# Two attention steps' value matmuls put into one tick, in an attention and FFN kernel on 8 cores

## The diff under test

A step's values get the tick that its following step would have, where the step has an even index in its pair and isn't the pair's last. `IN_PAIR` is the index of each step in its pair. The rest of the schedule (the limit of two steps in a tick, HOLD, and all that other engines derive from the tick of a pair's last values) is as before.

```diff
 LAG, HOLD = {1: 3, 3: 6}, {1: 4, 3: 7}
 V_TICK, VALUES = [], {}
+IN_PAIR = [_i for _c in range(16) for _p in range(8) for _i in range(STEPS[_c] // 8)]
 for _n, _s in enumerate(STEP):
-    _t = TICK[_n] + LAG[PACE[_s[0]]]
+
+    _t = TICK[_n if IN_PAIR[_n] % 2 or _s[5] else _n + 1] + LAG[PACE[_s[0]]]
     if _n > 0:
         _t = max(_t, V_TICK[-1] + (HOLD[PACE[_s[0]]] if _s[4] else 0))
     while len(VALUES.get(_t, [])) >= 2:
```

## What the kernel has to compute

```python
xn = layernorm(x)                                 # x: 16 x 2048 x 1024
a = xn + global_attn(rmsnorm(xn))                 # causal, keys and values by a latent of 256
s = a + local_attn(rmsnorm(a))                    # causal, window of 256
g = silu(proj(gelu(fc(xn))))                      # fc, proj: weights rounded to 8 bits, plus LoRA
out = x + s * g
# in each attention, H = 16 heads of 64, 4 heads of keys and values:
scores = einsum('bhqd,bhkd->bhqk', q, k) / sqrt(64)
probs = softmax(where(mask, scores, -1e30))
o = einsum('bhqk,bhkd->bhqd', probs, v) @ wo
```

## Baseline

| what | us |
|---|---|
| median of 3 runs | 3043.67 |
| lowest, highest of them | 2807.1, 3077.52 |
| the profiled execution | 2804.35 |
| its span on the slowest core | 2802.8 |
| TensorE matmul, busy | 2399.3 (86%) |
| ScalarE, busy | 1337.6 (48%) |
| VectorE, busy | 1214.4 (43%) |
| GpSimd, busy | 623.3 (22%) |

### One profiled run, no edit

How to read it: one execution, slowest core, us unless ns; L and a number is a source line. 1 busy time by engine, 2 the same in 40 slices (tenths; PEclk the granted TensorE clock), 3 DMA queues, 4 the chain that set the end, 5 groups by cost and what they waited for, 6 DMA issues and landing times.

```text
span 2802.8 us, 44667 instructions; the slowest of 8 cores (2785.3 to 2802.8 us)
## 1 busy us (share of the span) xinstructions
PE 2399.3 (86%) x14618; PEld 1028.0 (37%) x14768; DVE 1214.4 (43%) x1798; ACT 1337.6 (48%) x1883; POOL 623.3 (22%) x1001
## 2 busy tenths in 40 slices
PE   1568888887788888898888988779999999999997
PEld 1223333233232223344443433334444444444443
DVE  6676574666775644356555655310211201102102
ACT  2145677674456667755665555563123132132230
POOL 5021110001111100444665554650000000000000
PEclk9778999999799999888999988879999999999999
DMA  6121233433434441251332322547211211212111
GB/s 187 69 80 63 74 114 107 136 122 116 154 106 133 130 116 35 91 147 69 107 106 81 117 91 76 165 135 254 76 36 56 81 40 61 72 34 75 38 38 53
DMA packets 121135, 268.89 MB, mean 96 GB/s; under 512 B 21504, under 2 KB 26624, under 8 KB 120912
## 3 DMA queue, kind: packets, MB, share of 16 engines
q1 hardware_dynamic: 105472, 214.10, 23.3%
q0 software_dynamic: 14384, 47.72, 5.7%
q10 hardware_dynamic: 1056, 4.19, 0.4%
HBM read 191.52 MB, written 78.64 MB: 96 GB/s over the span
## 4 chain that ended last, share of the span: by engine, by line
PE 66%; DVE 11%; issue 11%; ACT 6%; DMA 4%; POOL 1%; DVEq 1%; SPq 0%; ACTq 0%; POOLq 0%
PE ps L880 16%; PE ps L893 16%; PE ps L836 6%; PE ps L656 6%; PE ps L711 6%; PE ps L819 6%; PE ps L846 5%; ACT arena L913 3%; DMA arena<-W_proj 2%; PE ps L680 1%; DVE arena L1182 1%; ACT arena L923 1%; PE ps L642 1%; DVE arena L1120 1%; PE ps L788 1%
## 5 line engine op out<-in xcount | busy, mean ns | idle before, releaser
L913 ACT ACTIVATE arena<-ps 128x1024 bf16<-128x1024 f32 (+2 forms) x768 | 736.7, 973 | 495.3 <-PE ps L819 492.4
L1364 POOL TENSOR_SCALAR_AFFINE_SELECT arena<-arena 128x256 bf16<-128x256 bf16 x512 | 243.8, 485 | 1188.6 <-ACT arena L913 1187.2
L880 PE MATMUL ps<-arena 128*128 128x512 bf16 x2048 | 443.3, 379 | 1.8 <-DVE arena L1244 1.8
L893 PE MATMUL ps<-arena 128*128 128x512 bf16 x2048 | 443.3, 379 | 0.0
L819 PE MATMUL ps<-arena 64*128 64x512 bf16 (+2 forms) x1984 | 305.6, 342 | 118.7 <-ACT arena L913 109.3
L1338 DVE SCALAR_TENSOR_TENSOR arena<-ps,arena 128x512 f32<-128x512 f32 x64 | 44.3, 692 | 718.6 <-PE ps L893 718.6
L836 PE MATMUL ps<-arena 128*64 128x512 bf16 (+2 forms) x1984 | 320.2, 358 | 22.9 <-DVE arena L1159 16.5
L711 PE MATMUL ps<-arena 128*128 128x512 bf16 x946 | 283.8, 414 | 40.3 <-DVE arena L1224 17.9
L846 PE MATMUL ps<-arena 128*64 128x512 bf16 (+3 forms) x1664 | 306.7, 377 | 0.0
L656 PE MATMUL ps<-arena 128*128 128x512 bf16 x952 | 271.9, 401 | 32.0 <-DVE arena L1244 14.8
L1041 ACT ACTIVATE arena<-ps,arena 128x512 bf16<-128x512 f32 x256 | 175.2, 687 | 250.9 <-PE ps L880 250.8
(11 more groups left out here) (119 smaller groups left out, 2388.5 us busy)
## 6 DMA issues: line engine op xcount, KB each, us to landing
arena<-W_fc SPq DMA_DIRECT2D x64, 512.0 KB, 3.9
arena<-W_proj SPq DMA_DIRECT2D x64, 512.0 KB, 5.0
arena<-x SPq DMA_DIRECT2D x32, 512.0 KB, 4.4
wqT<-arena SPq DMA_DIRECT2D x64, 256.0 KB, 2.2
arena<-x POOLq DMA_DIRECT2D x32, 512.0 KB, 4.5
out<-arena POOLq DMA_DIRECT2D x32, 512.0 KB, 5.3
arena<-xnT SPq DMA_DIRECT2D x15, 1024.0 KB, 5.6
xnd<-arena SPq DMA_DIRECT2D x32, 256.0 KB, 2.0
```

Of the source, the lines that this page charges most:

```text
L880: i = t.matmul(bank(fk % 4), wfcT[:, fk, k, :], fx[sp % 2][:, :, k, :], start=(k == 0), stop=(k == 7))
L893: i = t.matmul(bank(4 + n % 4), h2[:, fk, 128 * tci:128 * (tci + 1)], wpjT[:, 4 * half:4 * half + 4, fk // 8, fk % 8, :], start=(fk == 0), ...
L913: s_.activation(ptb[n % N_PT][:, :, q0:q1], ps[:, 1024 * j:1024 * (j + 1)].rearrange("p (h q) -> p h q", h=2)[:, :, q0:q1], AF.Exp, scale= ...
L1364: i = p.affine_select(out=ap, in_=ap, pattern=[[0, 2], [1, 128]], compare_op=ALU.is_ge, fill=0.0, base=0, channel_multiplier=-1)
```

## A guess before measuring

TensorE was taken to bound the changed units; 96 merges at 0.1 us give about 10 us, about 8 after waits, so 2807.1 us becomes 2799 us, range 2778 to 2822, no change by the 2% bound (chance 0.94).

## Measured

About level: a run takes 0.19% more time than it did.

The change took 2807.98 us (median of 12 runs) where the kernel before took 2804.28 us (median of 12). The ratio is 1.0019, with a 95% interval of 1.0010 to 1.0028: slower by about 5 us. The forecast, 8 us faster, had the sign wrong.

A forecast was written before the change was run, and what follows sets the result against it.

The forecast's parts named there:

- What bounds the changed units, TensorE at about 1.2 us a tick: In unit 3, one TensorE tick takes 1.19 us with no wait, against 1.02 us for the step's exponential.
- About 0.1 us saved by a merge, the change from spare work to values: On TensorE, each merge saves one change from spare work to values, about 0.1 us.
- 96 merges: Two merges per pair in units of 11 steps, four in units of 15, over 8 pairs and two sequences.
- "About 8 us" left of the saving: Whole kernel: about 10 us saved, less what falls where TensorE waits anyway, leaves about 8 us, 0.3%.
- The strongest rival, scores waiting longer for ScalarE: Scores behind merged values queue at ScalarE; 0.25 us more exposed per merge costs 24 us, about 2821 us; no separate chance.
- The ticks of a pair's last values stay, and so does the rest of the program: Outside the merges the schedule was to stay as before, with no matmul removed; no cost was counted there.

The follow-up runs named there:

- the second execution of before: The kernel before, run again with no edit: ratio 0.9997 (0.9986 to 1.0007) to the kernel before.

## Review

### Why the prediction was wrong

A merge is one place where the change puts the values (probabilities times V, and row sums) of two attention steps into one tick; a unit is 512 query rows of one attention, walked in 8 pairs of heads.

The main cause of the slower kernel (ratio 1.0019) is the last merge of a unit, that is, the values of one attention step moved into the first ticks of the next unit, above all at the end of unit 7; after it TensorE runs longer at half clock in units 9 to 11, which the change does not touch. Four results show that this merge costs the time. With merges in the last pairs of units 3 and 7 alone, 8 of 94, the kernel was as slow as with all (ratio 1.0019, 1.0005 to 1.0032). With the change less the last merges of units 3 and 7, the ratio was 1.0005 (0.9993 to 1.0017), and the mean span of a core was 1.5 us above before, where the change had at least 5.4. With no merges in any last pair it was 1.8 us below before. And the kernel before with the last merge of unit 7 alone was 3.9 us slower (1.3 to 6.5). What is not the last merge's alone is the loss in units 9 to 11. They took 251.9 us (mean of the cores) in the second execution of before and 257.4 with the change, but also 254.3 to 255.2 us in the two kernels that keep most merges and lack the last one.

Point by point:

- **What bounds the changed units, TensorE at about 1.2 us a tick: right in most pairs, not in all.** Pair 4 of unit 7, with four merges, went from 17.8 to 17.9 us at full clock, while the waits of its scores for the exponential went from 1.2 us (one wait) to 2.3 us (four).
- **About 0.1 us saved by a merge, the change from spare work to values: right in the single place, too large as a mean.** Pair 3 of unit 7, with four merges, went from 22.99 to 22.50 us, 0.12 for each, but pairs 1 and 2 of that unit gained 0.06 and 0.08 for each, and pair 1 of unit 3 lost 0.33 us over four. Over all, 5 to 6 us for 94 merges are 0.06 for each. The Trainium skill, in "TensorEngine Tiling (Array Packing)", Key Properties, says that changing the tiling mode drains the engine; the trace agrees, with 0.10 us more from spare work to values than from one step's row sums to the next step's values.
- **96 merges: miscounted, without effect.** The first pairs of units 2 and 6 have one each and not two, which leaves 94 in the units of 11 and 15 steps; one more is in unit 0, where the first step of the whole kernel is not held back.
- **"About 8 us" left of the saving: half right at full clock, wrong in time.** Step by step between exponentials, over cores whose clock was full in both kernels (over 390 of 416 steps), units 2, 3, 6 and 7 gained 5 to 6 us with the change and 6 to 8 us with merges kept out of the last pairs, by whether means or medians of the cores are taken. But with the last pairs left out the mean span of a core fell by only 1.8 us (2791.1 against 2792.9), and the ratio of 0.9990 has an interval up to 1.0002. The rest goes with the clock: time at half clock rose from about 330 us (core time times one less the clock, times two) to 343 us there, and to 345 us with the change. The mean clock was 0.9386 and 0.9383 against 0.9409; by what way the merges cause that was not isolated.
- **The strongest rival, scores waiting longer for ScalarE: real, as the forecast feared, but small.** On core 0 the waits of scores for the exponential rose from 111.8 to 119.5 us. In pair 3 of unit 7 they cost nothing; in pair 4 they took the whole saving. The kernel's net loss lies where spare work is missing, at the end of a unit: there values were what filled the wait. Held back a tick, they ran after it, and one such wait grew from 0.31 to 0.68 us.
- **The step that failed: "The ticks of a pair's last values stay, and so does the rest of the program", from which the sum had savings alone.** It put two terms at nothing. The first is the values' worth as filler: at the end of unit 7 the last merge put a step's values behind a wait, and the first pair of unit 8 took 9.86 us for 9.11 (0.3 us of it came back in the step before), that of unit 4 9.40 for 8.64. The second is the clock. In units 9 to 11, whose program stays, it went from 0.94 to 0.92 with 5.5 us more; in units 12 to 15 1.8 us came back. A balance, as an estimate: 5 to 6 us gained at full clock, 1.5 lost in those two first pairs, and at most 7.5 lost in 15 us more at half clock (where a matmul took 0.46 us in place of 0.24) leave 3 to 4 of the 5.4 us; the rest isn't located.

The outcome of units 9 to 11 is not settled by their code. With the kernel before and the last merge of unit 7 alone, cores 0 and 1 ran the same program in the same execution, and took 257.3 and 251.9 us. In one pair of unit 9, TensorE waited 1.7 us on the one and 1.4 us on the other for VectorE; on the first its clock fell at the end of that wait and the pair took 10.89 us, on the second it stayed full and it took 9.29 us.

The time goes with something that is there already when unit 9 begins. All 8 cores of each of the seven profiled executions, 56 in all, were at half clock (1.2 GHz) at that moment. Where that lasted 1.8 to 2.0 us into unit 9, units 9 to 11 took 251.7 to 251.9 us; where it lasted 3.5 to 3.7 us, 256.1 to 256.4 (one core 253.6); where it lasted 4.5 to 5.0 us, 257.1 to 257.4. The last case occurs only with the last merge of unit 7: on all 8 cores with the change and with merges in the last pairs of units 3 and 7, on 5 of 8 with that merge alone. The middle one occurs only without it: on 2 of 16 cores of before, on 6 of 8 without merges in last pairs, on 5 of 8 with the change less two merges. This is a match, not an experiment: no run moved the start of unit 9 by itself.

What stays open is why the cores arrive at unit 9 in these three ways, and why one kernel has a single way on all cores and another two. Each kernel's split is from one execution (two of before). Nor was the loss of the end of unit 3 measured apart from that of unit 7.

### What to carry to other kernels

Grouping instructions of one weight shape saved about a tenth of a microsecond at a single place, and half of that on the mean, but independent matmuls also serve as filler: before you move them together, look for stretches without spare work, at the ends of units above all, and leave them spread there. Check a saving in more than one place: the next pair can lose it to another engine. A gain of 0.3% is smaller than what TensorE's clock can give or take in code you have not touched, so split the time by stage and by granted clock before you credit or blame the edit. Try the part of a schedule change at a boundary by itself: here one merge of 94 carried 3.9 us (1.3 to 6.5) of a loss of about 5.

### What the runs showed of the hardware

At full clock the spans repeat to about 0.01 us: the first pair of unit 8 took 9.11 or 9.12 us on all 8 cores in both profiled executions of before, and 9.86 us on all 8 with the change. Where cores differed in units 9 to 11, the granted clock differed as well.

Not every wait of TensorE of this length is followed by half clock: waits of 1.7 and 1.4 us at the same instruction ended at half clock on one core and at full clock on the other. The Trainium skill, in "TensorE: Matmul & The Clock Gate", Part 1, says that the gate's timing does not reset when a kernel starts, so that the same kernel sees the change of clock at different points. The two cores with one program, 257.3 and 251.9 us, agree with that.

Not expected was that such a pattern can be the same on all cores. With the change, units 9, 10 and 11 took 86.7, 83.4 and 87.3 or 87.4 us on every core, and with the kernel before, run again, 84.6 or 84.7, 81.4 or 81.5 and 85.7 or 85.8 us.
